# An earlier request for the first half of the experts' weights, ahead of the list reads

## The edit

From iteration 1 on, GpSimd issues `weights_a(u + 2)` right behind the two writes of `enlist` and ahead of `slots(b + 4)` and `slots(b + 5)`. In the iterations -2 to 0 it stays behind them. The waits of each request, and the order of the other requests, stay as they are.

```diff
                 put(b)
                 for i in routed(c):
                     enlist(i)
+            if u >= 1:
+                weights_a(u + 2)
             if u >= -2:
                 slots(b + 4)
                 slots(b + 5)
+            if -2 <= u < 1:
                 weights_a(u + 2)
```

## The program it belongs to

```python
x = L0_attn_x                                   # (16, 2048, 1024)
mod = (_silu(L0_c) @ L0_wmod).reshape(16, 6, 1, -1)
sa, ca, ga, sb, cb, gb = (mod[:, i] for i in range(6))   # ga, gb kept at least 0.25 in size
h = _layernorm(x) * (1 + ca) + sa
x = x + ga * causal_mean(h)                     # mean over the tokens up to this one
h = _layernorm(x) * (1 + cb) + sb
probs = softmax(h @ gate_w.T)                   # 8 experts
weights, selected = top_k(probs, 2)
comb = sum(one_hot(selected) * weights)
out = sum(comb[:, e] * (h @ expert_w[e].T + expert_b[e]) for e in range(8))
x = x + gb * out
```

## The kernel as it stood

| | before |
|---|---|
| time, median of 3 runs | 1508.25 us (1492.44 to 1508.75) |
| profiled execution | 1490.6 us, span of its slowest core 1488.6 us |
| spans of the 8 cores | 1457.7 to 1488.6 us |
| PE busy | 1382.2 us (93%) |
| VectorE busy | 682.7 us (46%) |
| GpSimd busy | 593.8 us (40%) |
| ScalarE busy | 321.4 us (22%) |
| moved by the DMA engines | 306.37 MB, mean 206 GB/s |

### One profiled run, no edit

The page is one execution under the profiler, slowest core; times in us unless marked ns, Lnnn a source line. Parts: engine busy times, 40 slices in busy tenths (PEclk is TensorE's granted clock), DMA queues, the critical chain, the costliest instruction groups (busy, mean ns, idle before and its releaser), DMA issues.

```text
span 1488.6 us, 14455 instructions; the slowest of 8 cores (1457.7 to 1488.6 us)
## 1 busy us (share of the span) xinstructions
PE 1382.2 (93%) x4120; PEld 690.1 (46%) x4120; DVE 682.7 (46%) x1707; ACT 321.4 (22%) x467; POOL 593.8 (40%) x437
## 2 busy tenths in 40 slices
PE   6897564999999999999999999999999999999996
PEld 2344442455544454445544545544444444444442
DVE  2277656565555555555655655444333222223231
ACT  1012332222323222222222322221111111111110
POOL 0123443444444444454544545533333334343431
PEclk9999566999999999999999999998788899999998
DMA  9995467777889898888889887788775765946452
GB/s 286 278 290 151 96 125 189 223 226 227 230 228 235 226 230 235 228 228 232 246 211 257 217 237 215 228 218 227 221 222 180 231 181 149 286 93 170 74 162 42
DMA packets 57469, 306.37 MB, mean 206 GB/s; under 512 B 14496, under 2 KB 14624, under 8 KB 46880
## 3 DMA queue, kind: packets, MB, share of 16 engines
q0 software_dynamic: 38016, 226.81, 56.5%
q1 hardware_dynamic: 19232, 78.13, 18.5%
q10 hardware_dynamic: 144, 0.52, 0.1%
HBM read 297.94 MB, written 72.00 MB: 249 GB/s over the span
## 4 chain that ended last, share of the span: by engine, by line
PE 48%; DMA 30%; issue 10%; POOL 6%; DVE 4%; ACT 1%; POOLq 0%; DVEq 0%; SPq 0%; ACTq 0%
PE ps L316 36%; DMA slots<-vals,posI 15%; DMA out<-yb,lt 7%; PE ps L249 5%; DMA hG<-h1s,lt 4%; PE ps L309 2%; POOL out L922 2%; PE ps L257 2%; DMA wsl<-wmod 2%; DMA lt<-slots,rowsI 2%; PE ps L290 1%; POOL slots L842 1%; PE ps L266 1%; POOL lt L860 1%; POOL h L836 0%
## 5 line engine op out<-in xcount | busy, mean ns | idle before, releaser
L316 PE MATMUL ps<-wsl,hT 128*128 128x512 f32 x2272 | 1023.4, 608 | 1.0 <-ACT hT L769 1.0
L316 PEld LDWEIGHTS ps<-wsl,hT 128*128 128x128 f32 x2272 | 434.8, 195 | 518.7 <-issue 518.7
L636 DVE TENSOR_TENSOR yb<-ps,wsl 128x512 f32<-128x512 f32 x142 | 98.2, 691 | 498.4 <-PE ps L316 412.8
L922 POOL DMA_INDIRECT out<-yb,lt x71 | 131.3, 1850 | 289.1 <-DVE yb L642 195.8
L860 POOL DMA_INDIRECT lt<-slots,rowsI x71 | 68.9, 970 | 332.6 <-DMA slots<-vals,posI 297.9
L769 ACT COPY hT<-ps 128x512 f32<-128x512 f32 x142 | 76.6, 589 | 464.6 <-PE ps L309 447.2
L642 DVE TENSOR_TENSOR yb<-yb,Gt 128x1024 f32<-128x1024 f32 x71 | 111.4, 1569 | 8.1 <-DVE yb L636 0.9
L831 POOL TENSOR_TENSOR xb<-xt,bbc 128x1024 f32<-128x1024 f32 x32 | 75.7, 2367 | 89.4 <-DVE bbc L434 68.6
L249 PE MATMUL ps<-wsl,lhsC 128*128 128x512 f32 x192 | 89.9, 626 | 19.9 <-DMA wsl<-wmod 19.9
L309 PE MATMUL ps<-cst,hG 128*128 128x128 f32 x568 | 76.9, 280 | 27.8 <-DMA hG<-h1s,lt 25.9
L735 ACT COPY lhsC<-ps 128x512 f32<-128x512 f32 x64 | 34.7, 588 | 314.3 <-PE ps L280 314.2
(11 more groups left out here) (100 smaller groups left out, 895.3 us busy)
## 6 DMA issues: line engine op xcount, KB each, us to landing
wsl<-wmod SPq DMA_DIRECT2D x24, 1024.0 KB, 10.9
xt<-x SPq DMA_DIRECT2D x32, 512.0 KB
out<-x SPq DMA_DIRECT2D x32, 512.0 KB
h1s<-h SPq DMA_DIRECT2D x26, 512.0 KB, 14.7
h1s<-wsl SPq DMA_DIRECT2D x6, 512.0 KB, 4.3
lt<-slots,rowsI POOLq DMA_INDIRECT x71
hG<-h1s,lt POOLq DMA_INDIRECT x71
out<-yb,lt POOLq DMA_INDIRECT x71
```

What stands on the lines that cost most here:

```text
L316: return mm(bank(j, og)[:, :], hT[:, s * D + k * 128: s * D + (k + 1) * 128], wsl[:, w * WS + k * D + og * 512: w * WS + k * D + og * 512 ...
L636: tt(yb[:, o:o + 512], bank(j, og)[:, :], wsl[:, w * WS + 8 * D + og * 512: w * WS + 8 * D + og * 512 + 512], ALU.add).then_inc(sem, 1)
L922: eng.indirect_dma_start(out=out[:, :], out_offset=token(j), in_=yb[:, (j % 3) * D:(j % 3 + 1) * D], in_offset=None, compute_op=ALU.add).t ...
```

## A guess before measuring

The prediction took PE as the bound in the 24 paired iterations, busy 710.13 of 720 us. A stall of about 0.7 us in each of 22 iterations gave 1508 + 15 = 1523 us, between 1493 and 1562 us.

## On the chip

Change in run time: +3.5%.

The changed kernel takes 1558.06 us (median of 4 runs, 1546.17 to 1568.76), the kernel before 1504.7 us beside it: 1.035 times as long (95% interval 1.022 to 1.048). Now and then an execution is slowed by a lower granted clock on one die; such executions are left out of every ratio, and a run that had too few others has none.

A forecast was written before the change was run, and what follows sets the result against it.

The forecast's parts named there:

- no change beyond 2% as the likeliest outcome: Whole kernel: a time within 2% of the kernel before, chance 0.62.
- a slowdown beyond it at one third: Whole kernel: slower by over 2%, chance 0.33.
- That PE was the bound, with 10 us at most to be won.: Paired iterations, 500 to 1220 us: PE busy 710.13 of 720 us, so perfect transfers give back about 10 us, 0.7%.
- That the early request could start only some 3 us earlier, and that the gather would then go out about 7 us later.: GpSimd's queue: weights request stands some 15 us earlier, really starts 3 us earlier; gather goes out about 7 us later.
- The 11 to 12 us: List reads behind the 2.1 MB request: lists come 11 to 12 us after the entries' landing instead of 5 us.
- That the gather, freed of what had stood ahead of it, would land only 1 to 2 us later.: Gather in GpSimd's queue: with nothing left ahead of it, it lands 1 to 2 us later than before.
- a stall of 0.7 us in each of 22 rounds: Paired iterations: PE's work about 35.5 us, GpSimd's loop about as long, so a stall of about 0.7 us in each of 22.
- the second half of the weights some 6 us later and a queue empty for 2 to 3 us more: GpSimd's queue, each round: second weights request moves back some 6 us; queue runs empty 2 to 3 us more.
- the forecast's upper case: Paired iterations: both gathers come 2.5 us late each round, giving 1563 us; no chance of its own given.

## Looking back

### Why the prediction had the direction and missed the size

Forecast were 1523 us, 15 us more than before, within 1493 to 1562 us, with no change beyond 2% as the likeliest outcome and a slowdown beyond it at one third. Measured were 1558.06 us, 53.4 us and 3.5% more.

**The main cause.** With the weights asked for ahead of the list reads, the two small list reads stand behind 2.1 MB in the one queue of GpSimd, and all that GpSimd issues later in a round waits for their answer. Its gathers waited 113.1 us for lists in the whole run, 17.6 us before. GpSimd's loop of requests and landings had next to no slack: a round took 36.2 us on the slowest core, and PE needs 35.4 us for its work in one. With the change the gather goes out 23.1 us behind the first list entry of the round and not 20.4 us, and the round is 39.0 us. Over all 24 rounds this is 54.1 of the 55.6 us by which the span of the slowest core grew. PE's idle time ahead of the transposes of gathered tokens shows where they end: 84.3 us, 25.9 us before.

Two runs carry it. With the new order but no earlier start the kernel took 1.075 times the time before and PE stood 126.6 us for gathers, so the order is the harm and the early start makes up for a part of it. With the first store of results of a round alone moved ahead of the gather, into the wait for the lists, the changed kernel took 1.000 times the time before.

**What stays open.** Behind the list reads the DMA engines run dry (share 0.47 from 6 to 12 us behind the first of them, 0.95 before). It is argued and not shown that this is how the late lists become lost time. The kernel before has a stretch as dry, just ahead of the list reads (0.40 over 6 us, 0.95 after the change), and over whole rounds the share is 0.83 before and 0.86 after. The rival account is GpSimd's chain of waits: for the entries, for the lists, and for the landing of the first store before it may issue the second (50.8 us from 470 to 1100 us on the slowest core of the changed kernel). Moving the store relieves both at once. Two other runs point different ways. With 1.9 us of idle work on GpSimd ahead of the gather, in the old order, the gather was 1.0 us later and the kernel took 1.001 times the time before. With an addition and the first store ahead of the gather, in the old order, the gather was 3.3 us later, the engines were not dry behind the list reads (0.98), and the rounds still grew to 38.2 us in the one execution of it that was profiled. With the addition alone moved, in the new order, it took 1.022 times (1.005 to 1.039).

**That PE was the bound, with 10 us at most to be won.** It held: the transfers ended at PE's waits, and no run beat the kernel before by more than its interval.

**That the early request could start only some 3 us earlier, and that the gather would then go out about 7 us later.** The 11 to 12 us that the forecast set between the start of the weights and the return of the lists came out where the request was held back until the entries had landed: the gather went out 11.9 us behind the request in the mean. With the early request the gather follows the first list read by only 7.2 us, 2.4 us more than before. So a good part of the weights had been moved when the last entry was reported as landed: in the 6 us ahead of the first list read the engines moved 196 GB/s, before 103 GB/s. The Trainium skill (DMA: Bandwidth & Descriptors, "Two DMAs through the same engine are not ordered") says that nothing orders transfers across the 16 engines and that only the full count of the semaphore tells that all has landed; engines that are through with their entries may so go on to the weights. These times agree with it, though no row shows a single engine.

**That the gather, freed of what had stood ahead of it, would land only 1 to 2 us later.** The mechanism held and went further. From issue to landing the first gather of a round took 5.1 us (cores 4, 6 and 7), before 9.8 to 10.0 us (cores 2 and 3), so by these numbers this gather, 2.4 us later out, landed some 2 us sooner behind the first list read, not later. PE stood more for the other gather, which goes out behind the second half of the weights: of its waits in the rounds from 470 us on, slowest core, 16 with 30.0 us are for the second gather of a round and 11 with 11.3 us for the first; before they were 1 with 0.3 us and 7 with 9.6 us.

**The step that failed: a stall of 0.7 us in each of 22 rounds.** The forecast expected the second half of the weights some 6 us later and a queue empty for 2 to 3 us more. It then set the loss at 0.7 us, a term that it works out from no row, as if a loop as long as PE's own work would hide most of it. PE needs 35.4 us for a round and the loop of GpSimd and its transfers was 36.2 us on the slowest core already, so nothing was hidden: the second half of the weights was 2.2 us later there, not 6 us, and in sum the engines were no emptier than before, and yet the round grew by 2.8 us, four times the term. The measured time lies inside the range because the range reached up to the forecast's upper case, both gathers 2.5 us late in each round and 1563 us. That case was the nearest: on the slowest core the first gather was 2.7 us later behind the entries and the second 1.7 us (32.0 us, before 30.3 us).

**A clock that looked like a cause and is not the main one.** In the changed kernel six of the eight cores had a stretch with the granted clock of PE near 0.8; on core 0 it was 0.79 from 520 to 640 us, with PE busy for the full 40 us of each window, after 35.98 and 37.72 us of 40 in the two windows before:

```profile
480.00:520.00 40.00, 37.72 (x118) 18.95 (x117) 21.71 (x56) 9.81 (x14) 16.17 (x12) 0.97 0.90 240
520.00:560.00 40.00, 40.00 (x107) 19.65 (x106) 17.94 (x51) 9.93 (x14) 16.79 (x12) 0.79 0.93 221
```

(From the left: the window, its length, the busy time of PE, of its weight loads, of VectorE, ScalarE and GpSimd; then clock, DMA share and GB/s.) Before the change two cores had such a stretch, towards the end of the paired stage. But the slowest core of the changed kernel (1544.2 us) is one of the two that had none, and its PE was busy 1380.7 us, as before; its mean granted clock was 0.947, against 0.943 on the slowest core before. Its waits explain its time alone. Whether the stalls call for the lower clock is open.

### What to carry to other kernels

A small read whose answer the issuer needs belongs ahead of large transfers in the one queue of that issuer; here the other order cost 7.5% by itself and 3.5% with the earlier start. Where it can't be, put independent transfers between it and the wait for it, as the store was here. Before a request is moved forward, look over the whole round at what the engines move while the issuing engine waits for each small answer: filling one dry stretch can open another. When a loop of requests is as long as the compute that it feeds, count every microsecond added to it in full.

### What the runs showed of the hardware

- List reads behind 2.1 MB came back so that the gather could go out 7.2 us behind the first of them in the mean when the weights had been asked for ahead of the entries' landing, and 10.6 us behind it when the weights too had waited for that landing.
- The adding store of results takes much of the engines' time for its bytes. With the store alone moved into the stretch behind the list reads, the DMA share there is 0.96 at 197 GB/s. In one round of the changed kernel the share is 1.14 at 136 GB/s in the 6 us that begin 2 us behind the store's issue, against 0.97 at 330 GB/s in 6 us of weights. In these 6 us the store's packets of 4096 bytes took 673 ns each in the mean; the gather's, of the same size, took 243 ns in the 6 us before.
- An added 1.9 us of GpSimd's time in each of some 23 rounds, which made the gather 1.0 us later, changed nothing that can be measured (1.001).
